# A conditioned attention and FFN kernel: the edge pass first in the convolution, and the router's coefficients turned by VectorE

**Profiler page.** How to read it: one execution, slowest core, us unless ns; L and a number is a source line. 1 busy time by engine, 2 the same in 40 slices (tenths; PEclk the granted TensorE clock), 3 DMA queues, 4 the chain that set the end, 5 groups by cost and what they waited for, 6 DMA issues and landing times.

```text
span 130.3 us, 1653 instructions
## 1 busy us (share of the span) xinstructions
PE 125.6 (96%) x624; PEld 104.6 (80%) x624; DVE 89.7 (69%) x144; ACT 51.9 (40%) x89; POOL 0.5 (0%) x6
## 2 busy tenths in 40 slices
PE   6999999999999699999999999999999999999992
PEld 6887889888998378888788887888887888898891
DVE  4568999979998949999689994799902019302231
ACT  4299119998655663772505930240001007000000
POOL 1000000000000000000000000000000000000000
PEclk9999999999999999999999999999999999999999
DMA  3999999917799970062995000000260000000232
GB/s 131 314 376 337 415 429 393 420 68 162 182 264 226 382 317 0 0 141 61 251 226 126 0 0 0 0 0 0 83 244 0 0 0 0 0 0 5 87 145 90
DMA packets 14424, 19.14 MB, mean 147 GB/s; under 512 B 9137, under 2 KB 9809, under 8 KB 13521
## 3 DMA queue, kind: packets, MB, share of 16 engines
q1 hardware_dynamic: 14416, 19.04, 46.1%
HBM read 14.84 MB, written 4.19 MB: 146 GB/s over the span
## 4 chain that ended last, share of the span: by engine, by line
PE 69%; DVE 17%; DMA 6%; ACT 4%; issue 2%; POOL 0%; DVEq 0%; ACTq 0%; POOLq 0%
PE bank L721 13%; PE bank L722 13%; PE bank L723 13%; PE bank L802 6%; PE bank L803 6%; PE bank L808 6%; DMA x_sb<-spilled 4%; PE bank L714 3%; PE bank L717 2%; DMA spilled<-x 2%; DVE x L500 2%; DVE s_lo L490 2%; DVE cond_lo_sb L494 2%; DVE mix_rows L472 2%; PE bank L779 2%
## 5 line engine op out<-in xcount | busy, mean ns | idle before, releaser
L721 PE MATMUL bank<-z_hi_sb,ffn_hi 128*128 128x512 f32 (+1 forms) x36 | 13.4, 372 | 0.0
L723 PE MATMUL bank<-z_lo_sb,ffn_hi 128*128 128x512 f32 (+1 forms) x36 | 13.2, 367 | 0.0
L722 PE MATMUL bank<-s_hi,cond_lo_sb 128*128 128x512 f32 (+1 forms) x36 | 13.2, 366 | 0.0
L722 PE MATMUL bank<-z_hi_sb,ffn_lo 128*128 128x512 f32 (+1 forms) x36 | 13.2, 366 | 0.0
L721 PE MATMUL bank<-s_hi,cond_hi_sb 128*128 128x512 f32 (+1 forms) x36 | 13.2, 366 | 0.0
L723 PE MATMUL bank<-s_lo,cond_hi_sb 128*128 128x512 f32 (+1 forms) x36 | 13.2, 366 | 0.0
L802 PE MATMUL bank<-z_hi_sb,down_hi 128*128 128x512 f32 x32 | 12.8, 401 | 0.0
L576 DVE TENSOR_TENSOR x<-bank,x 128x512 f32<-128x512 f32 x7 | 4.6, 686 | 11.7 <-PE bank L723 11.5
L803 PE MATMUL bank<-z_hi_sb,down_lo 128*128 128x512 f32 x32 | 12.5, 390 | 0.0
L533 DVE STREAM_TRANSPOSE mask_sb<-bank 128x512 f32<-128x512 f32 x8 | 8.0, 1068 | 4.5 <-PE bank L789 4.5
L367 ACT CAST z_hi_sb<-mask_sb 128x512 fp32r<-128x512 f32 x8 | 5.0, 620 | 12.2 <-DVE mask_sb L533 12.2
(11 more groups left out here) (128 smaller groups left out, 250.2 us busy)
## 6 DMA issues: line engine op xcount, KB each, us to landing
x_sb<-in_x SPq DMA_DIRECT2D x8, 256.0 KB, 7.6
x<-in_x_t SPq DMA_DIRECT2D x2, 1024.0 KB, 7.8
spilled<-x SPq DMA_DIRECT2D x8, 256.0 KB, 3.2
x_sb<-spilled SPq DMA_DIRECT2D x8, 256.0 KB, 5.0
out<-x SPq DMA_DIRECT2D x7, 256.0 KB, 2.3
w_raw<-in_attn_w SPq DMA_DIRECT2D x4, 256.0 KB, 4.3
w_raw<-in_attn_w2t SPq DMA_DIRECT2D x4, 256.0 KB, 4.5
mask_sb<-in_mask SPq DMA_DIRECT2D x2, 512.0 KB, 7.0
```

The costliest lines, as they stand in the source:

```text
L721: pe.matmul(dst, lhs_hi, rhs_hi, start=first, stop=False)
L722: pe.matmul(dst, lhs_lo, rhs_hi, start=False, stop=False)
L723: return pe.matmul(dst, lhs_hi, rhs_lo, start=False, stop=last)
```

**Old kernel.**

- time, median of 3 runs (lowest to highest): 132.76 us (132.33 to 132.94)
- profiled execution: its own time, its span: 132.11 us, 130.3 us
- granted TensorE clock, mean of the span: 1.0 of full speed
- TensorE busy: 125.6 us, 96% of the span
- VectorE, ScalarE busy: 89.7 us, 51.9 us
- VectorE transpose of a convolution bank, 128x512, mean of 8 (L533): 1068 ns
- last low part of h in half 0 ends; first matmul of `delta` in half 0 starts: 79.68 us; 82.86 us
- low parts of the main tile in half 0, last one ends (L528): 46.79 us

**Task.**

```python
x = x + attn(cond(x, c))                      # first residual: mix of channels, masked matrix, GELU
z = conv1d(x, weight, groups=4, padding=4)    # 32 channels, 9 taps
z = z + (c @ c_weight.T)[:, :, None] + bias[None, :, None]
base   = einsum('bsi,oi->bso', z, W_org)
q      = einsum('bi,ki->bk', z.mean(axis=1), Wq)
coeffs = softmax(q @ lora_keys.T / sqrt(128), axis=-1)      # 32 x 8
h      = einsum('bsi,eir->bser', z, lora_down)
delta  = einsum('be,bser,ero->bso', coeffs, h, lora_up)
out = x + base + delta
```

**Modification.** In `conv` the four matmuls of `edge2` against `edge_w2` (edge, low weight, and context) come first and open the banks; the main tile's high part follows, then the edge against the high weight, then the low part. `coef_on_rows` and its PSUM target are gone: VectorE turns `coef` (now 32 rows, of which 16 are used) in four 32x32 transposes into `coef_rows`. One tile of ones serves both uses.

```diff
-        coef = sb("coef", [P, E, RC])
-        coef_rows = sb("coef_rows", [P, BG])
+        coef = sb("coef", [B, E, RC])
+        coef_rows = sb("coef_rows", [P, B])
...
-            nc.gpsimd.memset(ones[:, :], 1.0).then_inc(ones_ok, 1)
-            nc.gpsimd.memset(ones_r[:, :].bitcast(F32), 1.0).then_inc(ones_r_ok, 1)
+            nc.gpsimd.memset(ones, 1.0).then_inc(ones_ok, 1)
...
             def coef_to_rows(g):
-                dve.wait_ge(coef_mm, g + 1)
-                nc.vector.tensor_copy(coef_rows[:, :], coef_ps).then_inc(coef_rows_ok, 1)
-                dve.wait_ge(coef_rows_ok, g + 1)
+                dve.wait_ge(coef_ok, g + 1)
+                for v in range(P // B):
+                    nc.vector.transpose(coef_rows[v * B:(v + 1) * B, :],
+                                        coef[:, :, :].rearrange("b e r -> b (e r)")[:, v * B:(v + 1) * B]).then_inc(coef_rows_ok, 1)
+                dve.wait_ge(coef_rows_ok, (g + 1) * (P // B))
...
+                pe.wait_ge(edge2_ok, g + 1)
+                for grp in range(GROUPS):
+                    pe.matmul(dst(grp), edge_w2[:, g, grp].rearrange("p s o -> p (s o)"), conv_cols(edge2, grp),
+                              start=True, stop=False)
                 for grp in range(GROUPS):
                     pe.wait_ge(main_hi_ok, g * GROUPS + grp + 1)
-                    pe.matmul(dst(grp), conv_hi[:, 0, cols(grp)], conv_cols(main_hi, grp), start=True, stop=False)
+                    pe.matmul(dst(grp), conv_hi[:, 0, cols(grp)], conv_cols(main_hi, grp), start=False, stop=False)
                     pe.matmul(dst(grp), conv_lo[:, cols(grp)], conv_cols(main_hi, grp), start=False, stop=False)
-                pe.wait_ge(edge2_ok, g + 1)
                 pe.wait_ge(edge_lo_ok, g + 1)
                 for grp in range(GROUPS):
-                    pe.matmul(dst(grp), edge_w2[:, g, grp].rearrange("p s o -> p (s o)"), conv_cols(edge2, grp),
-                              start=False, stop=False)
                     pe.matmul(dst(grp), conv_hi[:, 1, cols(grp)], conv_cols(edge, grp), start=False, stop=False)
...
-            def coef_on_rows(g):
-                pe.wait_ge(coef_ok, g + 1)
-                pe.matmul(coef_ps, coef[:, :, :].rearrange("b e r -> b (e r)"), cpart("eye")[:, 0:BG], start=True, stop=True).then_inc(coef_mm, 1)
-
-            def base(g, c):
+            def base(c):
                 cols = slice(c * P, (c + 1) * P)
                 for q in range(Q):
-                    if c == 0 and q == 2:
-                        coef_on_rows(g)
...
-            pe.wait_ge(ones_r_ok, 1)
             pe.wait_ge(zeros_ok, 3)
...
-            pe.wait_ge(coef_rows_ok, 1)
-            base(0, 3)
+            pe.wait_ge(coef_ok, 1)
+            base(3)
```

More of the change, by code:

```diff
@@ L65, in adaln_attn_ffn @@
         const_sb = sb("const_sb", [P, CONST_N])
-        ones = sb("ones", [P, P])
         ones_r = sb("ones_r", [P, P], F32R)
+        ones = ones_r[:, :].bitcast(F32)
         table_dummy = sb("table_dummy", [1, 3])
@@ L167, in adaln_attn_ffn @@
         keys_ps = bank[4][:, 0:Q * E]
-        router_ps, coef_ps = bank[7][0:BG, 0:E], bank[7][:, 64:64 + BG]
+        router_ps = bank[7][0:BG, 0:E]
         small_in, const_in, kernels_in, wq_in = sem("small_in"), sem("const_in"), sem("kernels_in"), sem("wq_in")
@@ L177, in adaln_attn_ffn @@
         down_in, ffn_in, up_in = sem("down_in"), sem("ffn_in"), sem("up_in")
-        ones_ok, ones_r_ok, zeros_ok, emb_ok = sem("ones_ok"), sem("ones_r_ok"), sem("zeros_ok"), sem("emb_ok")
+        ones_ok, zeros_ok, emb_ok = sem("ones_ok"), sem("zeros_ok"), sem("emb_ok")
         w1_hi_ok, w1_lo_ok, w2_hi_ok, w2_lo_ok = sem("w1_hi_ok"), sem("w1_lo_ok"), sem("w2_hi_ok"), sem("w2_lo_ok")
@@ L198, in adaln_attn_ffn @@
         zsum_ok, router_mm, router_step, router_exp_ok = sem("zsum_ok"), sem("router_mm"), sem("router_step"), sem("router_exp_ok")
-        coef_ok, coef_mm, coef_rows_ok = sem("coef_ok"), sem("coef_mm"), sem("coef_rows_ok")
+        coef_ok, coef_rows_ok = sem("coef_ok"), sem("coef_rows_ok")
         h_mm, h_ok, h_hi, h_lo = sem("h_mm"), sem("h_ok"), sem("h_hi"), sem("h_lo")
@@ L567, in scale_h @@
                 nc.vector.tensor_tensor(h32[:, j, :].rearrange("p (o b) -> p o b", b=BG), h_ps[j][:, :].rearrange("p (o b) -> p o b", b=BG),
-                                        coef_rows[:, :].unsqueeze(1).broadcast_to([P, C, BG]), ALU.mult).then_inc(h_ok, 1)
+                                        coef_rows[:, 0:BG].unsqueeze(1).broadcast_to([P, C, BG]), ALU.mult).then_inc(h_ok, 1)
             def lo_of_h(g, j):
@@ L713, in keep_warm @@
                 for _ in range(n):
-                    pe.matmul(s_ps[0][:, 0:P], ones[:, :], ones[:, :], start=True, stop=True)
+                    pe.matmul(s_ps[0][:, 0:P], ones, ones, start=True, stop=True)
             def s_kind(lhs, rhs, d, q):
@@ L949, in _ @@
             pe.wait_ge(ffn_ok, Q)
-            base(0, 0)
-            base(0, 1)
-            base(0, 2)
-            pe.wait_ge(coef_rows_ok, 1)
-            base(0, 3)
+            base(0)
+            base(1)
+            base(2)
+            pe.wait_ge(coef_ok, 1)
+            base(3)
             pe.wait_ge(h_ok, Q)
@@ L973, in _ @@
                 h_lo_terms(j)
[L974 to L977, removed]
+            base(0)
+            base(1)
+            base(2)
+            pe.wait_ge(coef_ok, 2)
             pe.wait_ge(h_ok, 2 * Q)
```

**Forecast.** TensorE was taken to bound the kernel, busy 125.6 of 130.3 us. From 132.76 us, 0.97 for the filled hole and 0.46 for the router's matmul came off, giving 131.3 us, range 130.8 to 132.1.

**Effect.** Run time went down by 1.2%.

The change takes the kernel from 132.71 us (median of 4 runs, 132.33 to 132.94) to 131.12 us (4 runs, 131.01 to 131.24): a ratio of 0.9882, 95% interval 0.9863 to 0.9901, or 1.6 us faster (1.3 to 1.8 by the interval). The profiled execution took 131.24 us with a span of 129.4 us.

A forecast was written before the change was run, and what follows sets the result against it.

The forecast's parts named there:

- the router's matmul: Router's matmul leaving TensorE's stream in both halves: 0.23 us each time, 0.46 us together.
- the first term: Four edge matmuls moved into TensorE's idle time before half 0's main convolution pass: 0.97 us off the end.
- the second: Router's matmul taken out of TensorE's stream twice: 0.46 us off in the sum.
- The filled hole: TensorE's 0.98 us idle before the first convolution's main pass, filled by four edge matmuls: everything behind comes 0.97 us earlier.
- half 1 gains nothing from the order: Second half's convolution has no such hole before its main pass, so the new order is worth nothing there.
- The way to no gain: Small VectorE transposes each taking 1068 ns like a 128x512 one: VectorE 3.3 us later, time about 132.8 us.
- Its price of 1.5 us: With slow transposes, low parts of h come at 83, about 1.5 us after the shifted low-rank output wants them.

**Why the prediction was right.**

The prediction was 131.3 us (130.8 to 132.1), faster; the kernel takes 131.12, down from 132.71. The main cause is the one forecast: ahead of the convolution of half 0 (the first 16 of the 32 batches) TensorE stood idle until ScalarE had cast the first quarter of a main tile that comes back from DRAM, and four matmuls on data already there now run in that time. Over four traces in each order, the stage from the last eight matmuls ahead of that convolution to the first one behind it shrinks from 7.66 to 6.79 us in the mean, 0.88 us of the gain. The other part is the router's matmul taken out of TensorE's stream: everything behind half 0's convolution takes 78.63 us with it and 78.07 without, 0.57 us. Together that is 1.45 us, within the 1.3 to 1.8 us of the timed runs. That the sum came so close is in part luck, since the first term was 0.09 us too large and the second 0.11 too small.

Point by point:

- The filled hole was put at 0.97 us, the price of the four matmuls moved into it, and is worth 0.88 in the mean. The mechanism was right, the size came from one execution. The hole was 0.98 us in that trace and 0.50, 0.66 and 0.81 in three others of the old order: it opens between the end of TensorE's work and the landing of a load, and the two shift against each other from one execution to the next. Where the load lands about as late as in that first trace, the order saves 0.98 us; where it lands 0.5 us earlier, 0.76. With the new order alone the kernel took 131.70 us against 132.39 (0.26 to 1.10 us less), and the stage ran with no break, in 6.66 us.
- Not foreseen there: where the load lands late, the main pass does not run freely behind the filled hole. In the trace of the whole change its weight loads wait for each of ScalarE's four casts, and the stage takes 6.96 us, 0.3 more than the unbroken one.
- The forecast that half 1 gains nothing from the order held. With the old order put back in half 1 alone the kernel took 130.71 us, a ratio of 0.986 (whole change 0.988), and half 1's convolution takes 4.79 us in the old order and 4.85 in the new, so there the order costs 0.07 us and gains nothing.
- The router's matmul was put at 0.23 us in each half, 0.46 together. Around its two places TensorE's steps give back 0.24 and 0.22 us. The sum left out the steps just behind, which had also been a little longer: from its first matmul to the first one behind it, each half's linear layer is 0.28 us shorter (11.16 to 10.88 and 11.32 to 11.04). With the transposes alone, in the old order of the convolution, the kernel ran at a ratio of 0.9963 to the kernel before, 0.49 us less (0.16 to 0.81), near the forecast.
- The way to no gain, small transposes that cost as much as large ones, did not come about: they take 0.20 us each against 1.07 for a 128x512 one, 0.90 us for four, and VectorE has the low parts of h done 3.1 us before TensorE wants them. Its price of 1.5 us was too high as well: it moved TensorE's work forward and left VectorE's where it was, though VectorE's list moves forward with the convolution, and it counted the router's saving of both halves ahead of a point that only half 0's precedes. By the trace after the change, four transposes of 1.07 us would add 3.37 us to the 79.20 at which the low parts end, and 82.57 is only 0.24 us behind the 82.33 at which they are wanted (an estimate).
- Not foreseen: the profiled spans differ by 0.9 us only. The later trace lost 0.69 us before the convolution began. The single tile of ones that comes with the change does not explain it: alone it left the time at a ratio of 1.0009 (0.9982 to 1.0036), the whole change with two tiles has 0.9883, and over eight traces the last eight matmuls ahead of the convolution start between 41.15 and 42.38 us, 41.80 in the mean of the four with one tile and 41.76 of the four with two. It is the spread between executions.

**What to carry to other kernels.**

Where a dense engine waits for one late operand in the middle of a sum, look for a term of the sum whose operands are already there, and open with it; it pays up to the length of the hole and only there: in the half without a hole the same order gained nothing here. Look at what then paces the work behind the hole, too: here it was the casts of the late operand. A tiny matmul in a dense stream cost about as much as a full one here (0.23 us at its place for 16 columns, 0.28 with the steps just behind), so a small layout change was cheaper on an engine that had time to spare. Two single traces can hide or feign much of such a gain (here 0.69 of 1.6 us): compare lengths of stages, and take a hole's size from several executions.

**What the runs showed of the hardware that was not expected.**

TensorE's first matmuls run at about half speed: passes of the warm-up come 213 ns apart (1.06 us for a row of four), and 0.11 us apart from 4.0 to 4.1 us on in three traces, but only after the warm-up, between 4.7 and 6.2 us, in five others. The four matmuls behind the warm-up, of 128x512, then take 1.16 to 1.17 us (in the three, and in one whose step came at 4.7) or 1.63 to 2.01 us. The granted clock in the windows view reads 1.00 (the level of 2.4 GHz) in all of these stretches, so the row does not show what holds them back. Kernels with two tiles of ones had the step early in three traces and late in one; with one tile it was late in all four, and what decides it stays open. A late step is not the only thing that makes the start of the convolution late: the latest of all (42.38 us) had an early step, but ScalarE waited 3.64 us there for the second part of the first weights, where it had waited 2.47 in the first trace of the kernel before, and TensorE came to the matmuls of that part at 9.14 us instead of 7.86.
